# A recurrent attention block with a quantised gate: the first chunk's relayout tile to tile, two layer norms on another engine, and a new order of work in every body

## The chip, the cores and the metric

The kernel runs on 1 core of a Trainium2 chip, in fp32 throughout. Its engines work side by side and meet only at semaphores: TensorE (PE) multiplies matrices into PSUM banks, VectorE (DVE) and GpSimd (POOL) do arithmetic on tiles, ScalarE (ACT) evaluates functions and empties PSUM, and SyncE (SP) issues DMAs; ACT issues some too. Each engine takes its instructions strictly in the order in which they are written. The metric is the device time of one execution in microseconds (us).

## The reference

The input is x, 16 sequences of 256 steps with 128 features. It is layer-normed, then goes two ways. One way is a recurrent block, whose projections give eight sets per step:

```
q, k, v = silu(conv4(xn @ W_q)), ...            # causal, 4 taps; 16 heads of 8
q, k    = each head divided by its norm
upd, ret, cand = sigmoid(.), 1 - upd, silu(.)
per step t:
    vec = upd * rotate(blockdiag2x2(vec), angle_t) + ret * cand
    S   = alpha_t * S + beta_t * outer(k_t, v_t - S k_t)     # 8 x 8 per head
    read_t = S q_t
s = (concat(rmsnorm(reads), rmsnorm(vecs)) @ W_out + b_out) * sigmoid(og)
```

The other way is a gate, `g = silu(ffn(xn))`: a feed-forward of 128 to 352 and back (`silu(gate) * up`, then down), in which activations and weights are rounded to a 4-bit grid in blocks of 16. The output is `x + s * g`.

## The kernel before, in words

The 256 steps are cut into 8 chunks of 32 steps, c = 0 to 7. The projections work on tiles with features on the 128 partitions and 512 columns (16 sequences by 32 steps). The recurrence works with 16 sequences by 8 groups on the partitions, and on two steps at a time, so a chunk has 16 pairs. Between the two layouts every chunk is relaid through DRAM: a store that scatters the tile Z (`z_scratch`), and a load into the tile LB. SP does this in four parts: q and k (`store_qk`, `load_qk`, lines 331 and 347), v, the coefficients alpha and beta, and the rest, the rotation and the candidate (`store_rest`, `load_rest`). The outputs of the recurrence go back the same way: `relay_vec` (line 394) stores the vector states and loads them into OC, `store_reads` and `load_reads` do it for the reads.

The order of the work is written out by hand: each engine has a block with `before()` for the prologue, `body(ch, c)` once per chunk, and `after()`. Body c of an engine handles chunk c's recurrence, with pieces of the chunks around it: `nxt`, `nxt2`, `nxt3` are the chunks after it and `prv`, `prv2` those before.

- DVE's body runs 16 times `pair_step` (line 1237), the recurrence. In the middle of each pair `fill` places other DVE work by the pair's number m: `first_fill` for chunk 0, `middle_fill` (line 1364), `last_fill`. Such work is `h_mul` (line 1114, sigmoid-gated products of the feed-forward, which need ACT's `silu_gate`), `reads_reduce` (needs POOL's products PQ), `angle_round`, `inv_norms`, and the layer norm's `ln_stats`, `ln_aggregate`, `ln_inverse` (line 1080).
- POOL prepares the next chunk's keys (`prepb_norm`, `prepb_pair`), rounds the quantised tiles (`h_round`, line 525: long passes L502, L504 over 1408 elements), multiplies the state by the queries (`reads_odd`, `reads_even`, L537), and applies the gates.
- ACT evacuates projections, squares the relaid q and k for their norms (`squares`, line 832), applies the layer norm (`ln_normal`, line 734), and computes the rounding offsets (`h_offset`, `x_offset`), sigmoids and sines.
- PE makes the projections in seven turns on two alternating banks, `TURNS`: angle, candidate, q, k, v, update gate, alpha/beta. q, k and v are causal convolutions of four taps (L1476). It also makes the sums of squares (`sumsq`, L1514), the rotations (L1488), the feed-forward (`gate_up`, `down`), and the output gate (`out_gate`, line 1575), which shares a bank with the output sum (`sums_bank`).

In a middle body SP issues the load of the next chunk's rest first, then the inputs, then `relay_vec`, which waits for PE's and ACT's last use of OC (line 404), then q and k of the chunk after next. In the prologue the first X tiles come over ACT's queue; the 768 KB of convolution rows are broadcast to all partitions by a DMA and multiplied by the weights into `w_tap`.

## Time and profile before

| what | us |
|---|---|
| median of 3 runs (lowest, highest) | 559.42 (559.17, 562.2) |
| the profiled execution | 557.0 |
| its span on the core | 555.2 |
| DVE busy | 453.1 (82%) |
| PE busy | 378.2 (68%) |
| POOL busy | 361.2 (65%) |
| ACT busy | 232.3 (42%) |
| mean granted clock of PE, share of full speed | 0.774 |

Busy times overlap, so they do not add up to the span. Where one engine is busy for most of a stretch, the stretch can't be shorter than that engine's work; its idle time there, and what ends it, is what a reader looks for. Where an engine waits, the view names the instruction on another engine, or the DMA, that came last.

### The profile page before, as it was taken

The page shows a single profiled execution, that of the slowest core. Times are in us where ns is not written, and L with a number is a line of the kernel's source. Part 1 is how long each engine was busy: PE and PEld are TensorE (multiplying, and loading weights), DVE is VectorE, ACT ScalarE, POOL GpSimd, SP SyncE. Part 2 cuts the span into 40 slices and gives each one's busy share as a digit, 9 for nine tenths or more (in the row PEclk, how much of TensorE's full clock was granted, in tenths as well). Part 3 has the DMA queues.
Part 4 walks back from the last instruction along what each step waited for, and adds up shares of the span by engine and source line. Part 5 has one row for each costly group of instructions (what it writes and reads, how often), then busy time and mean ns, then how long its engine had stood idle before and what let it go on. Part 6 is the DMA issues. An engine that isn't in the chain of part 4 may idle for free.

```text
span 555.2 us, 5983 instructions
## 1 busy us (share of the span) xinstructions
PE 378.2 (68%) x1321; PEld 227.6 (41%) x1321; DVE 453.1 (82%) x1746; ACT 232.3 (42%) x427; POOL 361.2 (65%) x284
## 2 busy tenths in 40 slices
PE   0779559555974784687838796787748563783845
PEld 0334144243432532453534544563434252363634
DVE  3603998985899999878996899878978899999942
ACT  2545554763245622743345532742354224233411
POOL 2250166589759964699449974799439949933931
PEclk9999769978875898678965996688966755665655
DMA  5176517408241806066242906083333810301143
GB/s 159 38 117 127 93 27 152 77 2 172 36 82 39 166 33 115 0 120 138 32 81 52 181 24 113 5 140 95 52 62 69 169 20 1 95 1 20 38 94 77
DMA packets 205016, 43.24 MB, mean 78 GB/s; under 512 B 188274, under 2 KB 202674, under 8 KB 204980
## 3 DMA queue, kind: packets, MB, share of 16 engines
q1 hardware_dynamic: 202964, 41.94, 39.3%
q10 hardware_dynamic: 2016, 0.92, 0.6%
q8 instruction: 11, 0.18, 0.1%
q14 instruction: 25, 0.20, 0.1%
HBM read 23.45 MB, written 19.40 MB: 77 GB/s over the span
## 4 chain that ended last, share of the span: by engine, by line
DVE 23%; PE 22%; POOL 20%; ACT 9%; DMA 9%; issue 6%; SPq 0%; POOLq 0%; ACTq 0%; DVEq 0%
POOL PQ L537 10%; PE PJ L1476 9%; DMA z_scratch<-Z 5%; DMA LB<-z_scratch 3%; PE PJ L1488 3%; PE GATE_B L1514 3%; DVE MP L1250 3%; DVE S L1272 2%; DVE R L1158 2%; DVE D_B L1255 2%; DVE D_B L1262 2%; POOL Z L612 2%; PE UP_B L1541 2%; POOL HID L502 2%; POOL HID L504 2%
## 5 line engine op out<-in xcount | busy, mean ns | idle before, releaser
L1476 PE MATMUL PJ<-XC,w_tap 128*128 128x512 f32 x192 | 93.6, 634 | 17.0 <-ACT YA L799 15.8
L537 POOL TENSOR_TENSOR PQ<-S,Q 128x2048 f32<-128x2048 f32 (+4 forms) x25 | 73.5, 2971 | 3.5 <-DVE S L1280 3.4
L1476 PEld LDWEIGHTS PJ<-XC,w_tap 128*128 128x128 f32 x192 | 38.2, 202 | 66.5 <-issue 41.1
L1272 DVE SCALAR_TENSOR_TENSOR S<-S,GA,D_B 128x64 f32<-128x64 f32 x256 | 59.1, 272 | 0.0
L496 POOL TENSOR_TENSOR HID<-HID,h_s 128x1408 f32<-128x1408 f32 x8 | 20.7, 2589 | 58.3 <-DVE h_s L1098 58.3
L1213 DVE TENSOR_TENSOR VP<-LB,D_B 128x48 f32<-128x48 f32 x256 | 57.5, 225 | 0.0
L1250 DVE TENSOR_TENSOR MP<-S,K_B 128x256 f32<-128x256 f32 x128 | 53.5, 418 | 4.1
L1262 DVE TENSOR_TENSOR D_B<-K_B,DT 128x256 f32<-128x256 f32 x128 | 53.9, 421 | 1.0
L1514 PE MATMUL GATE_B<-SQ,ident 128*128 128x128 f32 x128 | 26.7, 393 | 40.9 <-ACT SQ L837 40.9
L502 POOL TENSOR_TENSOR HID<-HM,HID 128x1408 f32<-128x1408 f32 x8 | 25.3, 3162 | 44.2 <-ACT HM L749 44.2
L1255 DVE TENSOR_REDUCE D_B<-MP 128x32 f32<-128x256 f32 x128 | 53.4, 417 | 0.0
L1220 DVE TENSOR_REDUCE D_B<-VP 128x16 f32<-128x48 f32 x256 | 51.4, 201 | 0.0
L1514 PEld LDWEIGHTS GATE_B<-SQ,ident 128*128 128x128 f32 x128 | 24.8, 296 | 47.9 <-ACT SQ L837 47.7
L1488 PE MATMUL PJ<-YA,w_rot 128*128 128x512 f32 x32 | 26.7, 980 | 24.3 <-ACT RET L819 24.3
L1158 DVE TENSOR_REDUCE R<-PQ 128x256 f32<-128x2048 f32 (+5 forms) x18 | 38.9, 2162 | 5.2 <-POOL PQ L537 3.5
L785 ACT ACTIVATE Z<-PJ,conv_bias 128x512 f32<-128x512 f32 (+1 forms) x24 | 16.5, 686 | 61.0 <-PE PJ L1476 61.0
L1479 PE MATMUL PJ<-XNT,w_all 128*128 128x512 f32 (+1 forms) x64 | 36.6, 687 | 3.7 <-ACT XC L771 3.3
L1280 DVE TENSOR_TENSOR S<-S,D_B 128x128 f32<-128x128 f32 x128 | 36.6, 286 | 0.0
L1541 PE MATMUL UP_B<-w_gu,XQT 128*128 128x352 f32 x64 | 29.1, 541 | 9.1 <-DVE HID L1119 9.1
L1538 PE MATMUL GATE_B<-w_gu,XQT 128*128 128x352 f32 x64 | 29.7, 552 | 3.9 <-ACT SG L867 3.4
L1571 PE MATMUL O_B<-w_dn,HQT 128*128 128x128 f32 (+1 forms) x192 | 31.5, 310 | 0.0
L1119 DVE TENSOR_TENSOR HID<-SG,UP_B 128x352 f32<-128x352 f32 x32 | 16.5, 514 | 17.7 <-ACT SG L867 17.7
(200 smaller groups left out, 924.1 us busy)
## 6 DMA issues: line engine op xcount, KB each, us to landing
z_scratch<-Z SPq DMA_DIRECT2D x8, 768.0 KB, 7.2
LB<-z_scratch SPq DMA_DIRECT2D x8, 768.0 KB, 5.4
z_scratch<-Z SPq DMA_DIRECT2D x8, 512.0 KB, 5.7
LB<-z_scratch SPq DMA_DIRECT2D x8, 512.0 KB, 4.8
OC<-reads_scratch SPq DMA_DIRECT2D x16, 256.0 KB, 3.3
z_scratch<-Z SPq DMA_DIRECT2D x8, 256.0 KB, 5.2
LB<-z_scratch SPq DMA_DIRECT2D x8, 256.0 KB, 4.9
reads_scratch<-VH SPq DMA_DIRECT2D x8, 256.0 KB, 2.5
```

The source lines that it names most:

```text
L537: g.tensor_tensor(PQ[x][:, m0:m1, :, 0:HD].rearrange("q m (h j) i -> q (m h) j i", j=HD), S[:, slot:slot + n].rearrange("q m h j i -> q (m ...
L1158: ins = v.tensor_reduce(R[:, x, m0:m1, :].rearrange("q m l -> q (m l)"), PQ[x][:, m0:m1, :, :].rearrange("q m l i -> q (m l) i"), AX.X, ADD)
L1213: v.tensor_tensor(VP[:, :, :].rearrange("q (g e) f -> q g e f", e=2), LB[p][:, :, 3:6, t].rearrange("q (g e) f -> q g e f", e=2), bcast(VR ...
L1220: v.tensor_reduce(VR[:, slot, :, 0:2], VP[:, :, :].rearrange("q (g e) f -> q g e f", e=2), AX.X, ADD)\
L1250: v.tensor_tensor(MP[:, :, :, :, :], bcast(S[:, slot], 1, 2), bcast(keys[:, 0:2, :].rearrange("q x (h i) -> q x h i", i=HD), 3, HD), MUL). ...
L1255: v.tensor_reduce(PD.rearrange("q l x -> q x l"), MP[:, :, :, :, :].rearrange("q x h j i -> q x (h j) i"), AX.X, ADD).then_inc(s["pred"], 1)
L1262: v.tensor_tensor(OP.rearrange("q x (h j i) -> q x h j i", j=HD, i=HD), bcast(keys[:, 2:4, :].rearrange("q x (h i) -> q x h i", i=HD), 3, HD),
L1272: ins = v.scalar_tensor_tensor(S[:, new, hl].rearrange("q j i -> q (j i)"), S[:, slot, hl].rearrange("q j i -> q (j i)"), GA[p][:, hl, m:m ...
L1476: ins = mm(o, w_tap[:, u - 3, j, :], XC[:, :, j:j + CT], start=(j == 0), stop=(j == TAPS - 1))
L1488: mm(PJ[f][:, :], w_rot[:, f].rearrange("q g e -> q (g e)"), YA[:, :], start=True, stop=True)\
L1514: ins = mm(SS.rearrange("q (h t) -> q h t", h=2), ident[:, :], SQ[:, :, :].rearrange("q (h i) t -> q h i t", i=HD)[:, :, i, :], start=(i = ...
L1541: mm(UP_B[:, 0:F], XQT[:, t * 128:(t + 1) * 128], w_gu[:, 1, :], start=True, stop=True)\
```

## The change

Chunk 0 is relaid directly from tile to tile: for q and k, and for the rest, 16 transfers each (one per sequence), split between SP and ACT. v of chunk 0 still goes over DRAM. The tile Z becomes three tiles, with a sequence's columns together, so that one piece of a DRAM store is 256 or 384 bytes instead of 128. The layer norm of chunks 0 and 1 is applied by DVE. In the prologue X comes on both queues, the convolution rows come once and are spread over the partitions by three matmuls with a row of ones, and small first activations load ACT's tables ahead of use. PE's turns begin with q and k, and projections read XC. In every body SP stores and loads q and k ahead of the vector outputs' load; PE, ACT, DVE and POOL have the new orders that the diff shows. The output sum uses the bank UP_B. In the tail the last chunk's mean squares are made on DVE.

```diff
-            return PJ[1] if c == NC - 2 else GATE_B if c == NC - 1 else O_B
+            return PJ[1] if c == NC - 2 else GATE_B if c == NC - 1 else UP_B
...
+        def relay_qk(eng, b0, b1):
+            eng.wait_ge(s["pj_evac"], 3)
+            for b in range(b0, b1):
+                eng.dma_start(LB[0][b * HH:(b + 1) * HH, :, 0:2, :].rearrange("q l n t -> q l (n t)"),
+                              ZQ[:, b].rearrange("c n t -> c (n t)")).then_inc(lb_qk[0], 16)
...
-                store_qk((0, 0))
+                load_x((0, 1))
+                load_x((1, 0))
+                relay_qk(sp, 0, 11)
                 store_v((0, 0))
-                load_qk((0, 0))
                 load_v((0, 0))
-                store_rest((0, 0))
-                load_rest((0, 0))
+                relay_rest(sp, 0, 10)
...
+            def mean_squares_last(ch):
+                v.scalar_tensor_tensor(RS[:, :], flat, 1.0 / HD, flat, MUL, MUL).then_inc(s["last_sq"], 1)
...
+                v.tensor_reduce(rq[:, :], RS[:, :].rearrange("q (n j) -> q n j", j=HD), AX.X, ADD).then_inc(s["last_sum"], 1)
...
+                if m in (1, 3, 5, 7):
+                    h_mul(ch, (1, 3, 5, 7).index(m))
...
-                elif m == 3:
                     reads_reduce(prv, 1)
-                elif m == 4 and has(c, 2):
-                    angle_round(nxt2)
+                elif m == 4:
+                    reads_reduce(prv, 0)
                 elif m == 5:
                     pair_dots(nxt)
-                if m in (1, 4, 6, 7):
-                    h_mul(ch, (1, 4, 6, 7).index(m))
-                if m == 6:
-                    reads_reduce(prv, 0)
+                elif m == 6 and has(c, 2):
+                    angle_round(nxt2)
...
-                elif m == 3:
+                elif m == 2:
+                    angle_round(nxt)
+                elif m == 4:
                     ln_inverse(nxt2)
...
-                if m in (8, 9, 10, 12):
-                    h_mul(ch, (8, 9, 10, 12).index(m))
+                if m in (9, 10, 12, 13):
+                    h_mul(ch, (9, 10, 12, 13).index(m))
...
-            TURNS = ((1, W_ANG), (2, W_CAND), (3, -1), (4, -1), (5, -1), (6, W_UG), (7, W_AB))
+            TURNS = ((1, -1), (2, -1), (3, W_ANG), (4, -1), (5, W_CAND), (6, W_UG), (7, W_AB))
...
                 if c > 2:
-                    pe.wait_ge(s["sm"], c - 1)
+                    pe.wait_ge(s["v2"], c - 2)
                 mm(O_B[:, :], ones_row[:, :], bog_row[:, :], start=True, stop=False)
...
                     if has(c, 2):
-                        sine(nxt2)
                         evac_qkv(nxt2, 2)
+                        evac_cand(nxt2)
                     if has(c, -2):
                         vec_square(prv2)
                     reads_square(prv)
+                    if has(c, 2):
+                        sine(nxt2)
```

SP's issues in a middle body, from the vector outputs on. `reads_scratch<-VH` and `OC<-reads_scratch` are the vectors' store and load, the tiles Z, ZQ, ZV, ZR hold the projections. Before:

```order
L399 DMA reads_scratch<-VH 128x512
L405 DMA OC<-reads_scratch 128x16x32
L336 DMA z_scratch<-Z 256x16x32
L344 DMA z_scratch<-Z 128x16x32
L352 DMA LB<-z_scratch 128x16x64
L412 DMA reads_scratch<-RO 128x512
L420 DMA OC<-reads_scratch 128x16x32
L369 DMA ab_scratch<-AB 32x16x32
L377 DMA z_scratch<-Z 384x16x32
```

and now:

```order
L418 DMA reads_scratch<-VH 128x512
L354 DMA qk_scratch<-ZQ 128x16x64
L362 DMA LB<-qk_scratch 128x16x64
L370 DMA v_scratch<-ZV 128x16x32
L426 DMA OC<-reads_scratch 128x16x32
L433 DMA reads_scratch<-RO 128x512
L441 DMA OC<-reads_scratch 128x16x32
L403 DMA ab_scratch<-AB 32x16x32
L386 DMA z_scratch<-ZR 128x16x96
```

The store and load of q and k (256 rows of pieces before, 128 by 16 by 64 now) stand between the vector outputs' store and its load, instead of behind both.

PE's instructions in the first middle body, from the first gate matmul on; `w_tap` marks a convolution turn (q, k or v), `w_all` one of the other projections. Before:

```order
L1538 MATMUL GATE_B<-w_gu,XQT 128x352
L1541 MATMUL UP_B<-w_gu,XQT 128x352
L1479 MATMUL PJ<-XNT,w_all 128x512 x2
L1476 MATMUL PJ<-XC,w_tap 128x512 x4
L1538 MATMUL GATE_B<-w_gu,XQT 128x352
L1541 MATMUL UP_B<-w_gu,XQT 128x352
L1476 MATMUL PJ<-XC,w_tap 128x512 x4
L1538 MATMUL GATE_B<-w_gu,XQT 128x352
L1541 MATMUL UP_B<-w_gu,XQT 128x352
L1476 MATMUL PJ<-XC,w_tap 128x512 x4
L1527 MATMUL T_B<-RS,ident 128x64 x8
L1479 MATMUL PJ<-XNT,w_all 128x512
```

and now:

```order
L1609 MATMUL GATE_B<-w_gu,XQT 128x352
L1614 MATMUL UP_B<-w_gu,XQT 128x352
L1547 MATMUL PJ<-XC,w_tap 128x512 x4
L1609 MATMUL GATE_B<-w_gu,XQT 128x352
L1614 MATMUL UP_B<-w_gu,XQT 128x352
L1547 MATMUL PJ<-XC,w_tap 128x512 x4
L1550 MATMUL PJ<-XC,w_all 128x512
L1609 MATMUL GATE_B<-w_gu,XQT 128x352
L1614 MATMUL UP_B<-w_gu,XQT 128x352
L1547 MATMUL PJ<-XC,w_tap 128x512 x4
L1550 MATMUL PJ<-XC,w_all 128x512 x2
L1550 MATMUL PJ<-XC,w_all 32x512
```

The convolutions of q and k are the first two projections of the stretch, the angle follows them, and the update gate and alpha/beta come ahead of the reads' mean squares (`T_B<-RS`).

ACT's instructions in the prologue where the first chunk's q, k and v are evacuated (`Z<-PJ`, `ZQ<-PJ`, `ZV<-PJ`). Before:

```order
L792 ACTIVATE CAND<-PJ,b_all 128x512
L807 ACTIVATE YA<-YA 128x512
L784 ACTIVATE Z<-PJ,conv_bias 128x16 x3
L785 ACTIVATE Z<-PJ,conv_bias 128x16x29
L784 ACTIVATE Z<-PJ,conv_bias 128x16 x3
L785 ACTIVATE Z<-PJ,conv_bias 128x16x29
L784 ACTIVATE Z<-PJ,conv_bias 128x16 x3
L785 ACTIVATE Z<-PJ,conv_bias 128x16x29
```

and now:

```order
L823 ACTIVATE ZQ<-PJ,conv_bias 128x16 x3
L824 ACTIVATE ZQ<-PJ,conv_bias 128x16x29
L823 ACTIVATE ZQ<-PJ,conv_bias 128x16 x3
L824 ACTIVATE ZQ<-PJ,conv_bias 128x16x29
L840 ACTIVATE YA<-PJ,ang_bias 128x512
L245 DMA LB<-ZQ 8x16x64 x5
L823 ACTIVATE ZV<-PJ,conv_bias 128x16 x3
L824 ACTIVATE ZV<-PJ,conv_bias 128x16x29
```

q and k come ahead of the candidate and the sine (`YA<-YA`), and five of the sixteen small transfers are issued by ACT behind them.

## Rows read from the trace of the kernel before

**Rows 1.** The page: its first line, the span.

```profile
span 555.2 us, 5983 instructions
```

**Rows 2.** Busy time by stretch: bounds, length, PE, PEld, DVE, ACT, POOL (count), PE clock, DMA.

```profile
...
0.00:57.84 57.84, 38.17 (x109) 17.71 (x109) 21.83 (x68) 26.95 (x50) 15.07 (x24) 1.00 0.57 112
57.84:113.46 55.62, 34.42 (x97) 17.62 (x96) 51.09 (x222) 31.41 (x49) 28.85 (x29) 0.81 0.45 81
113.46:180.33 66.87, 45.88 (x157) 26.81 (x158) 55.82 (x212) 27.30 (x51) 54.52 (x38) 0.77 0.36 68
180.33:235.96 55.63, 38.03 (x152) 24.17 (x151) 53.30 (x214) 25.51 (x49) 38.64 (x31) 0.85 0.42 79
235.96:298.41 62.45, 45.02 (x165) 26.75 (x165) 53.83 (x214) 27.26 (x51) 45.51 (x36) 0.80 0.44 83
298.41:358.89 60.48, 47.73 (x165) 28.64 (x165) 53.75 (x214) 27.27 (x51) 45.47 (x36) 0.78 0.45 85
358.89:421.37 62.48, 46.45 (x166) 26.71 (x165) 52.61 (x203) 26.12 (x47) 45.50 (x36) 0.80 0.41 78
421.37:476.93 55.56, 33.54 (x118) 22.13 (x118) 51.83 (x202) 17.00 (x31) 47.67 (x39) 0.59 0.35 69
```

**Rows 3.** Waits, whole span: engine, line, releaser; us in total, times, longest.

```profile
...
DVE HID L1119 <- ACT SG L867: 17.7, 11, 3.4
...
DVE SM L1192 <- PE O_B L1600: 11.0, 4, 4.4
```

**Rows 4.** The chain that ended last in 270 to 307 us: start, length, what.

```profile
...
274.54 5.96 DMA z_scratch<-Z
...
280.52 4.74 DMA LB<-z_scratch
```

**Rows 5.** ACT in order of time, body 3: start, length, instruction, [idle before, releaser].

```profile
...
266.16 0.69 ACT L785 ACTIVATE Z<-PJ,conv_bias 128x512 f32<-128x512 f32 x1 [2.97 <-PE PJ L1476]
...
285.28 1.06 ACT L837 ACTIVATE SQ<-LB 128x1024 f32<-128x1024 f32 x1 [6.58 <-DMA LB<-z_scratch]
```

**Rows 6.** Waits of SP's queue, whole span.

```profile
...
SPq L404 <- PE T_B L1619: 99.2, 6, 19.5
```

**Rows 7.** PE in order of time, prologue and body 0.

```profile
...
16.17 3.75 PE L1479 MATMUL PJ<-XNT,w_all 128*128 128x512 f32 x4 [1.85 <-ACT XC L771]
...
83.62 0.75 PE L1538 MATMUL GATE_B<-w_gu,XQT 128*128 128x352 f32 x2
...
84.80 3.60 PE L1476 MATMUL PJ<-XC,w_tap 128*128 128x512 f32 x8
```

**Rows 8.** Instructions on the tile ln_sd: count, ns least/median/longest, first and last start.

```profile
...
L1085 DVE SCALAR_TENSOR_TENSOR ln_sd<-ln_mv,ln_sd x8: 164/165/2601, 11.2 to 344.7; 128x4 f32<-128x4 f32 x8
```

**Rows 9.** ACT in order of time, prologue and body 0.

```profile
...
13.12 1.77 ACTq L727 DMA_DIRECT2D X<-hidden_in  x4
...
29.38 0.67 ACT L785 ACTIVATE Z<-PJ,conv_bias 128x464 f32<-128x464 f32 x1
...
45.85 1.05 ACT L837 ACTIVATE SQ<-LB 128x1024 f32<-128x1024 f32 x1
...
61.40 0.63 ACT L807 ACTIVATE YA<-YA 128x512 f32<-128x512 f32 x1 [3.16 <-POOL YA L599]
```

**Rows 10.** DVE in order of time, end of the prologue and body 1.

```profile
...
57.84 0.69 DVE L1235 COPY K_B<-KK 128x512 f32<-128x512 f32 x1
...
138.16 0.71 DVE L1140 TENSOR_SCALAR YN<-YA 128x512 f32<-128x512 f32 x1 [3.56 <-ACT YA L799]
...
146.38 0.52 DVE L1119 TENSOR_TENSOR HID<-SG,UP_B 128x352 f32<-128x352 f32 x1 [1.84 <-ACT SG L867]
```

**Rows 11.** PE in order of time, tail.

```profile
...
536.51 3.68 PE L1527 MATMUL T_B<-RS,ident 128*128 128x64 f32 x16
```

**Rows 12.** SP's issues in order of time, prologue.

```profile
...
43.09 3.17 SPq L386 DMA_DIRECT2D ABL<-ab_scratch  x1
```

More of the change, by code:

```diff
@@ L28 @@
 PREP = 15
+RELAY = 16 * NB
 def build(nc, hidden, wcols, bcols, conv_rows, conv_cols, wblk, wffn_gate, wffn_up, wffn_down,
-          wout, rmsm_col, rmsv_col, b_og, b_out, out, zscr, abscr, rscr):
+          wout, rmsm_col, rmsv_col, b_og, b_out, out, qkscr, vscr, zscr, abscr, rscr):
     fp32, i32 = mybir.dt.float32, mybir.dt.int32
@@ new lines, in load_rest, with store_ab @@
+            def load_rest(ch):
+                (k, p), c = ch, num(ch)
+                sp.wait_ge(z_st, 16 * c)
+                if c > 1:
+                    sp.wait_ge(s["vec"], CT * (c - 1))
+                sp.dma_start(LB[p][:, :, 3:6, :].rearrange("q l n t -> q l (n t)"),
+                             zscr[p].rearrange("b (h l) n t -> (b h) l (n t)", l=LO)).then_inc(lb_in[p], 16)
+            def store_ab(ch):
+                (k, p), c = ch, num(ch)
+                sp.wait_ge(s["pj_evac"], 8 * c + 8)
+                if past(k):
+                    sp.wait_ge(ab_in[p], 16 * k)
@@ L474, in body @@
                 if has(c, 2):
+                    store_ab(nxt2)
                     store_rest(nxt2)
-                if has(c, -2) and c != NC - 1:
+                if has(c, -2):
                     store_out(sp, prv2, range(4))
+                if c == NC - 1:
+                    load_residual(prv)
+                    load_residual(ch)
             def after():
                 last = (NC // 2 - 1, 1)
-                relay_vec(last)
+                store_vec(last)
+                load_vec(last)
                 store_reads(last)
@@ L896, in reads_sqrt, with last_sqrt @@
                 a.activation(rq[:, :], RM, ACT.Sqrt, bias=eps[:, 2:3]).then_inc(s["rms_sd"], 1)
+            def last_sqrt():
+                act.wait_ge(s["last_sum"], 1)
+                a.activation(rq[:, :], rq[:, :], ACT.Sqrt, bias=eps[:, 2:3]).then_inc(s["rms_sd"], 1)
             def vec_square(ch):
@@ L1052, in after @@
                 last, last2 = (NC // 2 - 1, 1), (NC // 2 - 1, 0)
-                reads_square(last)
-                reads_sqrt(last)
+                last_sqrt()
                 vec_scale(last2)
@@ L1177, in reads_norm_last, with ln_normal @@
                                     MUL).then_inc(s["reads"], 1)
+            def mean_squares_last(ch):
+                c = num(ch)
+                dve.wait_ge(s["rd_red"], 2 * c + 2)
+                flat = R[:, :, :, :].rearrange("q x m l -> q (x m l)")
+                v.scalar_tensor_tensor(RS[:, :], flat, 1.0 / HD, flat, MUL, MUL).then_inc(s["last_sq"], 1)
+                dve.wait_ge(s["last_sq"], 1)
+                dve.wait_ge(s["reads"], 6 * c)
+                v.tensor_reduce(rq[:, :], RS[:, :].rearrange("q (n j) -> q n j", j=HD), AX.X, ADD).then_inc(s["last_sum"], 1)
+            def ln_normal(ch):
+                (k, p), c = ch, num(ch)
+                dve.wait_ge(s["ln_rstd"], 2 * c + 2)
+                for t in range(NG):
+                    v.tensor_scalar(XN[p][:, t, :], X[:, t, :], ln_sd[p][:, t, 1:2], ln_sd[p][:, t, 2:3], MUL, ADD)\
+                        .then_inc(s["xn_ready"], 1)
             def vec_inv(ch):
@@ L1389, in middle_fill @@
                     vec_inv(prv2)
-                elif m == 11:
-                    if has(c, 3):
-                        ln_inverse(nxt3)
+                elif m == 11 and has(c, 3):
+                    ln_inverse(nxt3)
                 elif m == 12:
@@ L1433, in after @@
                 reads_reduce(last, 0, EARLY, NM)
+                mean_squares_last(last)
                 vec_inv(last2)
@@ L1479, in project @@
                     ins = mm(PJ[u % 2][0:w, :].rearrange("q (b t) -> q b t", t=CT), w_all[:, col:col + w],
-                             XNT[p][:, :, :], start=True, stop=True)
+                             XC[:, :, BACK:], start=True, stop=True)
                 ins.then_inc(s["pj_done"], 1)
@@ L1538, in gate_up @@
                 mm(GATE_B[:, 0:F], XQT[:, t * 128:(t + 1) * 128], w_gu[:, 0, :], start=True, stop=True)
+                if t == 0 and c > 2:
+                    pe.wait_ge(s["sm"], c - 1)
                 if past(NG * c + t):
@@ L1680, in body @@
                     if has(c, 2):
-                        for n in range(3):
-                            project(nxt2, *TURNS[n])
+                        project(nxt2, *TURNS[0])
                     gate_up(ch, 2)
                     if has(c, 2):
-                        project(nxt2, *TURNS[3])
+                        project(nxt2, *TURNS[1])
+                        project(nxt2, *TURNS[2])
                     gate_up(ch, 3)
                     if has(c, 2):
+                        project(nxt2, *TURNS[3])
                         project(nxt2, *TURNS[4])
+                        project(nxt2, *TURNS[5])
+                        project(nxt2, *TURNS[6])
                     if has(c, -2):
@@ L1716, in after @@
                 last = (NC // 2 - 1, 1)
-                reads_meansq(last)
                 final_vec(last)
```

379 lines of the change are left out of this document (201 added, 178 removed).

## The prediction

> **What bounds the kernel now.** I read the page's busy times first: the span is 555.2 us [rows 1]. Then the busy time of each engine body by body [rows 2]: the reader is to see that in each body VectorE (DVE) is busy for nearly the whole length and no other engine is. Length minus DVE busy, the idle time of the recurrence, is 36.0 us before the first body (57.84 - 21.83), 4.5 in body 0, 11.1 in body 1, 2.3 in body 2, 8.6 in 3, 6.7 in 4, 9.9 in 5 and 3.7 in 6. A change that leaves the DVE's work as it is can win only these. So the next question is what DVE waits for in them. The list of waits says it: the gate products for the sigmoid on ScalarE (ACT), 17.7 us in 11 waits, and the sum of outputs for TensorE (PE), 11.0 us in 4 [rows 3]. Both stand at the end of a loop that goes through the DMA queue, and the chain of waits in body 3 shows its start: the store of q and k to DRAM (5.96 us), the load back (4.74 us) [rows 4], and ACT's squares, which waited 6.58 us for it [rows 5]. That chain was not late because the data was late: k left ACT at 266.85 (266.16 + 0.69), but the store began at 274.54 [rows 4, 5]. SP stood in between on the load of the vector outputs (line 404), on which it waits 99.2 us in 6 times [rows 6]. Behind ACT's squares in ACT's order stand the rounding offset of the gate products, the layer norm, the gates, and through PE's rotations and out_gate the next body's first sigmoid. This is the wait the DVE feels.
>
> **The change, part by part.**
>
> *Bodies 2 to 6.* SP stores q and k right after the vector store and takes the blocking load of the vector outputs last; what is now queued behind that load's wait is only the reads' store and load, alpha/beta and the rest store, which the body needs at its end. The store can start at 266.85 instead of 274.54, 7.7 us earlier, and that alone covers the 6.58 of ACT's wait [rows 4, 5]. PE also projects q and k first in its seven turns, two turns earlier than before (one conv turn is 3.60 us [rows 7]), so there is some slack above it. The pieces of q and k in DRAM become twice as long and half as many, which I count at nothing because the transfer is then covered; uncovered it would give at most the 5.96 of the store.
>
> What is late next? With the squares on time, ACT reaches the offset of the gate products sooner, POOL's long rounding passes begin sooner, and they meet a DVE instruction they met only once before: the fill of pair 11 writes four numbers per partition from two operands, takes 164 to 165 ns in seven of eight cases, and 2601 ns in the one that fell beside POOL's pass [rows 8]. By my count of the new order this meeting happens in bodies 2, 3 and 4, where that fill exists (chunks up to c+3 = 7): 2.60 - 0.17 = 2.43 us each. The ends are nothing and 2.43 in each; I take 2.43, the one row there is. Here the Trainium skill, "SBUF — State Buffer", section "SBUF: two separate sides", says that DVE and GpSimd share one port pair, held exclusively for a whole instruction by a DVE operation with two SBUF inputs or by a GpSimd one that reads SBUF. By that rule the meeting costs the rest of POOL's instruction each time, and the row of 2601 ns agrees; if the row were a chance, the sum would be 7.3 us less.
>
> The gate products themselves go to pairs 1, 3, 5, 7, the output sum leaves the O bank, so out_gate need not wait for that sum. From the layer-norm aggregate of one body to the next body's first sigmoid I count about 22 us of ACT, PE and POOL work, and the DVE's own way to its first gate product is as long. I therefore let that wait vanish, but with no slack: rival A. For the small gaps left I take 0.8 us per body (an estimate between nothing and the 2.3 us of body 2, the least of the middle bodies before). So the idle becomes 0.8 + 2.4 = 3.2 in bodies 2 to 4 and 0.8 in 5 and 6. Against before: +0.9, -5.4, -3.5, -9.1, -2.9, together -20.0 us. Body 7 has no such work and stays.
>
> *Prologue.* Two gains. First, q and k leave ACT sooner: before, k's first evacuation ended at 30.05 (29.38 + 0.67) [rows 9]. After, X comes on two queues ahead of the weights and DVE normalises instead of ACT; I count 5.0 us for this, and the projections of the angle and the candidate (3.75 us [rows 7]) with the waits between turns, 6.2 in all, now lie behind q and k. That gives 18.9. Second, the relay: before, from 30.05 to ACT's squares at 45.85 is 15.8 us [rows 9]; after it is eleven issues on SP at 0.44 (four X issues took 1.77 [rows 9]), 4.9 us, and one landing, for which I take the 4.74 of the load [rows 4]: 9.6. So 11.2 + 6.2 = 17.4 us less, and the first body's first copy moves from 57.84 [rows 10] to about 40.4. The other sixteen transfers go out on both queues beside this, and v still goes over DRAM with nothing waiting for it yet.
>
> On these small transfers the Trainium skill speaks against the change: "DMA: Bandwidth & Descriptors", section "Why a DMA increments its semaphore by 16 and not by 1", says that a transfer runs on the largest number of engines up to 16 that divides the slowest dimension of both sides. A destination of 8 partitions would then use 8 engines, and the data part would last twice as long; no run before shows such a transfer. By it the first body starts at most 4.7 us later, and the sum rises by at most as much.
>
> *Bodies 0 and 1.* Most of the 17.4 is not kept. Body 0 runs a chain of its own: from ACT's sine for chunk 1 at 61.40 to the first gate matmul at 83.62 [rows 7, 9] are 22.2 us through ACT, PE and POOL. The sine now comes at 52 to 58 (the angle's rounding moves from the first pair to the third, at 3.2 us a pair, 51.09/16 [rows 2]); the middle, 55.2, plus 22.2 is 77.4, and the two conv turns of chunk 2 that PE now takes ahead of it are 7.2 us (two of 3.60 [rows 7]). PE has idle time there that hides some; I leave 1.7 of it and get 79.1, 4.5 earlier than before. The ends are 77.4 and 84.6. From there on the body's gate products move to pairs 9 to 13 and h_scale to 14, one pair (3.2 us) later than before with the recurrence that much ahead, so POOL's reads products of body 1 come only 1 to 3.5 us earlier; I take 2.2. In body 1 the waits of 3.56 and 1.84 us [rows 10] are the angle's and the sigmoid's, which come earlier by the new turns: 5.4 goes. The reads' reduction at pair 2 instead of 3 meets POOL one pair sooner: 2.7 of the 3.2 comes back. Sum: -2.2 - 5.4 + 2.7 = -4.9 us at the start of body 2. The ends: -1 (nothing but the least of the chain) and -17.4 (the whole lead is carried).
>
> *Tail.* The last chunk's mean squares leave PE's 3.68 us [rows 11] for two DVE instructions over 512 elements; the nearest row is 0.69 for such a copy [rows 10]. 3.7 - 1.4 = -2.3 us, between -3 and, if POOL holds up one of the two as in [rows 8], 0.
>
> *Sum.* 555.2 - 4.9 - 20.0 - 2.3 = 528.0 us of span, with the 1.8 us that lie outside it 529.8, against 557.0 of the profiled execution. The median of the runs shown, 559.42, lies 2.4 above that execution, so the forecast is 532 us.
>
> **The rivals.** *A, the loop keeps holding.* The first gate product of each body is still late, since the way to it has no slack and PE's granted clock in bodies 0 to 5 is 0.77 to 0.85 [rows 2], so any step may be slower. Price: about 3 us (the longest such wait before was 3.4 [rows 3]) in five bodies, 15 us: 547. For it: the same two waits recur in every body before. Against: the 7.7 us that SP lost are a plain queueing loss, and PE has few waits of its own on that path.
>
> *B, more is won.* The lead of the prologue is carried by 12 of 17.4 us, or the meetings with POOL do not occur: 532 - 7 to 532 - 7 - 13, so 512 to 525. For it: in body 0 POOL is busy only 28.85 of 55.62 and ACT 31.41 [rows 2]. Against: body 0's chain is serial, and low shares are what a serial chain shows.
>
> *C, slower.* The small transfers do not overlap: each occupies its queue until it lands. The longest small issue in the prologue is 3.17 us [rows 12]. At that price eleven cost 34.9 instead of 4.9 and SP's ten of the rest 31.7 instead of 4.4; 57 us later, less some 10 of slack between the two, the first body would start near 88. If bodies 0 and 1 keep the idle they had (15.6), body 2 starts at 88 + 51.1 + 55.8 + 15.6 = 210.5 instead of my 175.4, +35: 567. It decides from about 3.0 us per transfer. For it: nothing before shows such a queue of transfers; against: the four X issues of 0.44 went out back to back.
>
> *D, it does nothing*, because the stores are early but the loads still wait: 557 to 561. Against: the 7.7 us.
>
> **How the numbers follow.** Forecast 0.52, A 0.22, B 0.18, C 0.05, D 0.03. About 0.5%, 2.8 us, is what a measurement can tell from no change. Faster by more than that: forecast, A, B: 0.92; within: 0.03; slower: 0.05. The forecast's own range is 524 (no meetings, 7.3 less) to 541 (the least lead, 3.9 more, no gain in the tail, 2.3, and gaps of 1.3 in place of 0.8 in five bodies, 2.5). With half of B and most of A the range that leaves out 2 in 10 is 512 to 549.
>
> **What would show it.** Right: ACT's squares without a wait for their load in bodies 2 to 6; SP's store of q and k within a microsecond of k's evacuation; DVE idle near 3 us in bodies 2 to 4 and near 1 in 5 and 6; a slow four-element DVE instruction at pair 11; the first body's copy near 40 us and body 2's start near 175; no PE mean squares in the tail. Wrong: the first gate product of each body still waiting for the sigmoid by 2 to 3 us (A); body 2 starting before 168 (B); SP's small issues of 3 us each (C). The largest weight lies on the loop in bodies 3 to 5, 18 of the 27 us; if its waits come back elsewhere, the forecast fails there.

## The result, and the profile after

The changed kernel takes 532.95 us (median of 4 runs, 530.52 to 534.1) against 559.29: a ratio of 0.9513 with a 95% interval of 0.9467 to 0.956. The forecast was 532. The profiled execution took 532.92 us, its span is 531.1, so 1.8 us lie outside again.

The page's busy times (share of the span, instructions):

```profile
...
PE 378.3 (71%) x1311; PEld 226.6 (43%) x1311; DVE 463.9 (87%) x1756; ACT 229.8 (43%) x420; POOL 362.6 (68%) x284
```

DVE's share rises from 82% to 87% while the span falls from 555.2 [rows 1]. The windows of the kernel after, cut at the first instruction of each body, columns as in [rows 2]:

```profile
...
0.00:47.68 47.68, 37.28 (x88) 16.35 (x89) 25.83 (x76) 20.65 (x37) 15.49 (x24) 0.96 0.43 83
47.68:114.79 67.11, 44.97 (x124) 22.01 (x122) 50.82 (x223) 33.24 (x54) 28.15 (x28) 0.83 0.33 74
114.79:180.00 65.21, 44.68 (x157) 26.79 (x158) 55.45 (x211) 29.41 (x53) 55.40 (x38) 0.81 0.31 70
180.00:236.47 56.47, 42.29 (x161) 25.80 (x160) 55.67 (x213) 26.85 (x50) 43.66 (x35) 0.84 0.38 88
236.47:293.01 56.54, 45.29 (x170) 27.88 (x170) 55.75 (x214) 28.04 (x52) 44.89 (x35) 0.80 0.39 91
293.01:349.50 56.49, 43.76 (x163) 26.96 (x162) 55.70 (x213) 26.92 (x51) 45.31 (x36) 0.79 0.40 92
349.50:402.35 52.85, 43.67 (x158) 27.56 (x157) 52.06 (x204) 25.39 (x46) 44.20 (x35) 0.78 0.36 86
402.35:455.65 53.30, 35.16 (x124) 21.85 (x122) 51.87 (x202) 19.31 (x35) 45.49 (x36) 0.63 0.29 67
```

Length minus DVE busy is what to read: bodies 2 to 5 now have 0.8 us of it and body 6 has 1.4, where [rows 2] had 2.3, 8.6, 6.7, 9.9 and 3.7. Bodies 2 to 6 together take 275.65 us (455.65 - 180.00) in place of 296.60 (476.93 - 180.33). But body 2 starts at 180.00, and before it started at 180.33: prologue and bodies 0 and 1 together give nothing. Body 0 has 16.3 us of idle in place of 4.5, body 1 9.8 in place of 11.1.

The list of waits (us in total, times, longest) shows the same thing. The waits of [rows 3] are gone: the output sum does not appear, the gate products have 2.6 us left. What leads now is the layer norm's root; the first body also waits once for the direct relay.

```profile
...
DVE ln_sd L1130 <- ACT ln_sd L768: 11.8, 4, 5.5
...
DVE K_B L1300 <- DMA LB<-ZR: 4.3, 1, 4.3
...
DVE HID L1166 <- ACT SG L908: 2.6, 3, 1.9
```

Eleven of the 11.8 us for the root are two waits, and both stand in body 0:

```profile
...
67.36 0.18 DVE L1130 RECIPROCAL ln_sd<-ln_sd 128x4 f32<-128x4 f32 x1 [5.50 <-ACT ln_sd L768]
...
113.11 0.18 DVE L1130 RECIPROCAL ln_sd<-ln_sd 128x4 f32<-128x4 f32 x1 [5.54 <-ACT ln_sd L768]
```

Body 4 by ACT, in order of time, answers to [rows 5]: the squares follow their predecessor without a wait.

```profile
...
311.54 0.69 ACT L824 ACTIVATE ZQ<-PJ,conv_bias 128x512 f32<-128x512 f32 x1 [2.35 <-PE PJ L1547]
...
330.05 0.30 ACT L768 ACTIVATE ln_sd<-ln_mv,eps 128x4 f32<-128x4 f32 x1 [5.07 <-DVE ln_mv L1125]
...
330.45 1.04 ACT L878 ACTIVATE SQ<-LB 128x1024 f32<-128x1024 f32 x1
```

and SP's issues there: the store of q and k goes out at 312.25, at once behind k's evacuation (311.54 + 0.69), and the vectors' load comes after it.

```profile
...
312.25 0.39 SPq L354 DMA_DIRECT2D qk_scratch<-ZQ  x1
315.56 0.52 SPq L362 DMA_DIRECT2D LB<-qk_scratch  x1
...
323.93 0.36 SPq L426 DMA_DIRECT2D OC<-reads_scratch  x1
```

The four-element instruction that met POOL once before [rows 8] has a median of 1378 ns and thus stands at 2.6 us in four of eight cases (bodies 1 to 4):

```profile
...
L1132 DVE SCALAR_TENSOR_TENSOR ln_sd<-ln_mv,ln_sd x8: 165/1378/2603, 5.4 to 334.9; 128x4 f32<-128x4 f32 x8
```

Such a held instruction counts as busy. So the time that it costs stands in DVE's busy time and not in its idle time: of the 10.8 us by which DVE is busier than before, 7.3 are the three cases more (2.43 each).

### The profile page after: what moved, and what is told of

The parts are those of the page before. It is cut to its first block, busy times and chain, and to the rows that moved or that the text cites. A ratio compares the mean times of both kernels' runs of the same rounds, so it can differ in the third digit from the quotient of the medians.

```text
span 531.1 us, 6001 instructions
## 1 busy us (share of the span) xinstructions
PE 378.3 (71%) x1311; PEld 226.6 (43%) x1311; DVE 463.9 (87%) x1756; ACT 229.8 (43%) x420; POOL 362.6 (68%) x284
## 4 chain that ended last, share of the span: by engine, by line
DVE 57%; PE 14%; POOL 12%; ACT 7%; issue 6%; DMA 2%; SPq 1%; ACTq 1%; DVEq 0%; POOLq 0%
DVE MP L1315 7%; DVE R L1206 6%; DVE S L1337 6%; DVE D_B L1320 6%; DVE D_B L1327 5%; DVE VP L1278 4%; DVE D_B L1285 3%; POOL PQ L566 3%; PE PJ L1547 3%; DVE S L1345 3%; DVE D_B L1139 2%; PE PJ L1559 2%; DVE ln_sd L1132 2%; DVE HID L1166 2%; PE GATE_B L1585 1%
## 5 line engine op out<-in xcount | busy, mean ns | idle before, releaser
L1585 PE MATMUL GATE_B<-SQ,ident 128*128 128x128 f32 x128 | 28.3, 410 | 27.5 <-ACT SQ L878 27.5
L1585 PEld LDWEIGHTS GATE_B<-SQ,ident 128*128 128x128 f32 x128 | 26.1, 311 | 29.9 <-ACT SQ L878 29.9
L908 ACT ACTIVATE SG<-GATE_B 128x352 f32<-128x352 f32 x32 | 14.8, 461 | 44.1 <-PE UP_B L1614 43.9
L1550 PE MATMUL PJ<-XC,w_all 128*128 128x512 f32 (+1 forms) x64 | 32.5, 604 | 0.6 <-ACT ZV L824 0.6
L1632 PE MATMUL T_B<-ident,HID 128*128 128x128 f32 (+1 forms) x96 | 20.9, 338 | 16.4 <-ACT HQT L916 10.8
```

The source lines that it names most:

```text
L1585: ins = mm(SS.rearrange("q (h t) -> q h t", h=2), ident[:, :], SQ[:, :, :].rearrange("q (h i) t -> q h i t", i=HD)[:, :, i, :], start=(i = ...
```

## The experiments

All ratios are to the kernel before, timed beside each run on the same chip. Its median there was 556.36 us for sp_back, sp_fwd, dram0 and nolock, 558.32 for after_ref, angle, hfirst and three, and 559.9 for the last three, so runs are compared by their ratios and not by their medians. The kernel after was run a second time, beside angle, hfirst and three (after_ref). "Start" is DVE's first copy of a body in the profiled execution; span and starts are of one execution each.

| run | median us | ratio | 95% | span | start 0 | start 2 | start 7 |
|---|---|---|---|---|---|---|---|
| before | 559.29 | 1 | | 555.2 | 57.84 | 180.33 | 476.93 |
| after | 532.95 | 0.9513 | 0.9467 to 0.956 | 531.1 | 47.68 | 180.00 | 455.65 |
| sp_back | 537.46 | 0.963 | 0.9585 to 0.9676 | 537.7 | 45.95 | 179.19 | 461.25 |
| sp_fwd | 539.44 | 0.966 | 0.962 to 0.97 | 536.4 | 57.88 | 180.15 | 458.54 |
| dram0 | 528.93 | 0.9485 | 0.9448 to 0.9523 | 526.6 | 42.48 | 174.88 | 449.70 |
| nolock | 524.96 | 0.9411 | 0.937 to 0.9452 | 523.9 | 47.22 | 177.49 | 447.46 |
| after_ref | 533.34 | 0.9533 | 0.9496 to 0.9569 | 532.2 | 46.77 | 180.45 | 455.36 |
| angle | 528.84 | 0.9462 | 0.9425 to 0.9498 | 527.2 | 44.07 | 174.48 | 450.19 |
| hfirst | 529.67 | 0.9478 | 0.9441 to 0.9515 | 526.9 | 44.53 | 175.84 | 451.38 |
| three | 518.07 | 0.9269 | 0.9229 to 0.9309 | 518.7 | 43.33 | 171.46 | 441.91 |
| four | 516.20 | 0.9223 | 0.9189 to 0.9257 | 513.8 | 42.71 | 168.30 | 438.35 |
| five | 516.83 | 0.924 | 0.9211 to 0.9268 | 516.8 | 42.95 | 169.01 | 441.36 |
| tailback | 534.86 | 0.955 | 0.9521 to 0.958 | 531.3 | 43.51 | 178.14 | 453.28 |

**sp_fwd: SP's order alone, in the kernel before.**

`relay_vec` is split into its store and its load, and the load goes behind the store and load of q and k:

```diff
...
-                    relay_vec(prv)
+                    store_vec(prv)
                 if has(c, 2):
                     store_qk(nxt2)
-                    store_v(nxt2)
                     load_qk(nxt2)
+                    store_v(nxt2)
+                if has(c, -1):
+                    load_vec(prv)
...
```

> The kernel before (559.29 us) with only this one part of the change: SP stores and loads q and k (and stores v) behind the vector outputs' store and ahead of their load. Theory 2, the place of the load was the loss: the store of q and k can start 7.7 us earlier, the 6.58 us wait of ACT's squares goes, and bodies 3 to 6 fall to the DVE's work: 16 to 20 us less, less up to 7 us for the slow four-element DVE instruction that then meets POOL in bodies 2 to 4: 540 to 547 us. Rival, that the new turns of PE, the other bank and the faster transfers are needed as well: 552 to 558 us.

539.44 us; the ratio of 0.966 is 540.3 of 559.29: theory 2's range, at its lower end, and far from the rival's 552. Bodies 2 to 6 take 278.39 us (458.54 - 180.15), 18.2 less than before, of the 20.95 that the whole change wins there. ACT's squares in body 3 no longer wait:

```profile
...
274.56 1.04 ACT L840 ACTIVATE SQ<-LB 128x1024 f32<-128x1024 f32 x1
```

For this wait the place of one blocking load was enough. The other bank for the output sum was not part of it, and DVE's wait for that sum is gone all the same. The slow four-element instruction now takes 2.6 us in bodies 1 to 4 here too, as in the kernel after. So the time understates what the order does: DVE's idle time in bodies 2 to 6 falls from 31.3 us [rows 2] to 6.4 (278.39 - 271.97), and 6.6 us of that come back as busy time.

```profile
...
sum 278.39, PE 205.61 PEld 124.47 DVE 271.97 ACT 122.71 POOL 223.30; mean PE 41.12 PEld 24.89 DVE 54.39 ACT 24.54 POOL 44.66
```

**sp_back: SP's order undone, in the kernel after.**

```diff
                     store_vec(prv)
+                    load_vec(prv)
                 if has(c, 2):
                     store_qk(nxt2)
...
-                    load_vec(prv)
                     store_reads(prv)
```

> The changed kernel (532.95 us) with one edit: in each body SP issues the blocking load of the vector outputs right behind their store again, ahead of the store of q and k. Theory 1, slack from several sides: in the changed kernel's body 4 the load of q and k has landed near 320 and ACT squares it at 330.45. With the edit the store waits until the vectors' load can be issued, at 323.9, and with the changed kernel's 3.3 us store and 4.1 us load it lands near 332, 1 to 2 us late, inside the 3 us that the first gate product has to spare; so the time stays within 531 to 537 us. Theory 2, as the prediction had it: the place of this load is what bodies 2 to 6 gained by, and putting it back returns most of the 20 us: 548 to 553 us.

Neither number came. The ratio is 0.963, 1.0 to 1.2% above the kernel after, 5.4 to 6.5 us; bodies 2 to 6 take 282.06 us (461.25 - 179.19), 6.4 more. By the time theory 1 was right that most stays, and wrong that all does. But the time hides half of what the order is worth. DVE's idle time in these bodies is 17.5 us (282.06 - 264.53), where the kernel after has 4.6: 12.9 more. DVE is at the same time 6.5 us less busy (264.53 against 271.05, the sum of the five rows above), because POOL's pass now begins later and the slow instruction meets it in body 1 alone.

```profile
...
sum 282.06, PE 206.91 PEld 129.12 DVE 264.53 ACT 125.95 POOL 223.30; mean PE 41.38 PEld 25.82 DVE 52.91 ACT 25.19 POOL 44.66
```

SP's issues in body 4, where this store is slowest, show what the old place costs: the store of q and k goes out half a microsecond behind the vectors' load and lands at 329.10, 5.7 us later. The median of these stores is 4.2 us here and 3.3 in the kernel after.

```profile
...
322.88 0.39 SPq L426 DMA_DIRECT2D OC<-reads_scratch  x1
323.37 0.95 SPq L354 DMA_DIRECT2D qk_scratch<-ZQ  x1
329.10 0.52 SPq L362 DMA_DIRECT2D LB<-qk_scratch  x1
```

ACT's squares then wait 3.56 us:

```profile
...
333.07 1.06 ACT L878 ACTIVATE SQ<-LB 128x1024 f32<-128x1024 f32 x1 [3.56 <-DMA LB<-qk_scratch]
```

In bodies 2 to 5 together they wait 12.4 us, against 25.4 in the kernel before and nothing in the kernel after. So the order is nearly sufficient but not necessary: alone it takes 24.9 of the 26.7 us of idle time away that the whole change does, and all the other parts without it take 13.8.

Why these other parts help is shown in part only. Counted from the starts of bodies 2 to 5, ACT's squares come 18.9 us earlier in sp_back than before (the four bodies together). For 10.1 us of that the store goes out earlier, because the vectors' load in front of it is released earlier; which of the new orders does this no run separates. For 8.8 us less time passes from the store to the squares, where the transfers are shorter. Of the kernel after, SP's stores (KB each, median us to landing) are

```profile
...
z_scratch<-ZR SPq DMA_DIRECT2D x7, 768.0 KB, 4.2
...
qk_scratch<-ZQ SPq DMA_DIRECT2D x7, 512.0 KB, 3.3
```

and of the kernel before, with pieces of 128 bytes in place of 256 and 384,

```profile
...
z_scratch<-Z SPq DMA_DIRECT2D x8, 768.0 KB, 7.2
...
z_scratch<-Z SPq DMA_DIRECT2D x8, 512.0 KB, 5.7
```

In the kernel before the store of q and k follows the vectors' load at once, so a part of its 5.7 us can be that load's. sp_fwd has the old pieces and the new place:

```profile
...
z_scratch<-Z SPq DMA_DIRECT2D x8, 512.0 KB, 5.4
```

**dram0: the first chunk over DRAM, as all others.**

```diff
...
-                relay_qk(sp, 0, 11)
+                store_qk((0, 0))
+                load_qk((0, 0))
                 store_v((0, 0))
                 load_v((0, 0))
-                relay_rest(sp, 0, 10)
+                store_rest((0, 0))
+                load_rest((0, 0))
...
-                relay_qk(act, 11, NB)
...
-                relay_rest(act, 10, NB)
```

> The changed kernel with the first chunk's q, k and rest relaid through DRAM by one store and one load each on SP (as all other chunks are), in place of the 32 small tile-to-tile transfers on SP and ACT. Theory 1, the small transfers are no gain: q and k are evacuated at 22.2; store 3.3 and load 4.1 land at 30, before ACT is ready for the squares at 32.0; the rest is stored at 33.8 and landed near 43.5 to 44, where the direct relay landed at 47.7; ACT is free of 8.4 us of issues, and the chain of body 0 starts 3 to 5 us earlier: 527 to 531 us. Theory 2, the direct relay is a gain: 6 to 10 us later first body, 533 to 543 us.

528.93 us; the span is 4.5 us below the kernel after's, and body 2 starts at 174.88. In time the interval overlaps that of the kernel after, so a gain is not certain; but theory 2's 6 to 10 us for the direct relay are excluded. The first body starts without a wait:

```profile
...
42.48 0.69 DVE L1300 COPY K_B<-KK 128x512 f32<-128x512 f32 x1
```

because one store and one load of the rest, issued at 32.80 and 37.20, have landed by then. In the kernel after, the sixteen transfers are still being issued at 41, and the wait ends at 47.66.

```profile
...
32.80 0.36 SPq L386 DMA_DIRECT2D z_scratch<-ZR  x1
37.20 0.53 SPq L394 DMA_DIRECT2D LB<-z_scratch  x1
```

From the first body on nothing else differs: bodies 0 and 1 take 132.4 us here and 132.3 in the kernel after. The whole 5.2 us of earlier start arrives at body 2.

**nolock: the four-element product without a second tile operand.**

```diff
-                v.scalar_tensor_tensor(ln_sd[p][:, :, 2], ln_mv[p][:, :, 0], -1.0, ln_sd[p][:, :, 1], MUL, MUL)\
-                    .then_inc(s["ln_rstd"], 1)
+                for t in range(NG):
+                    ins = v.tensor_scalar(ln_sd[p][:, t, 2:3], ln_mv[p][:, t, 0:1], ln_sd[p][:, t, 1:2], -1.0, MUL, MUL)
+                ins.then_inc(s["ln_rstd"], 1)
```

> The changed kernel with the layer norm's four-element product of mean and inverse deviation made by four one-element instructions with a scalar operand in place of one instruction with two tile operands. Theory 1, the 2.6 us of this instruction in bodies 1 to 4 are time that it stands blocked while POOL's long pass runs, because it reads two tiles: 2.60 less 4 x 0.15 = 2.0 us in each of three or four bodies, 6 to 8 us less: 525 to 527 us. Rival, the DVE is held there for another reason (a semaphore, the place): the time stays at 531 to 534 us and another instruction beside it is slow.

524.96 us, 0.9411: 5.7 to 6.8 us less than the kernel after by the ratios, 7.2 us of span, theory 1. The gain lies in bodies 1 to 4, where the instruction was slow: they are 2.4, 2.0, 1.2 and 1.7 us shorter. None of the 32 instructions takes over 214 ns, though they stand in the same places beside POOL's pass:

```profile
...
L1133 DVE TENSOR_SCALAR ln_sd<-ln_mv,ln_sd x32: 202/204/214, 5.4 to 329.9; 128x1 f32<-128x1 f32 x32
```

In the kernel after, the slow instruction ends when POOL's pass ends, here in body 4 at 337.51 and 337.48:

```profile
...
334.33 3.15 POOL L531 TENSOR_TENSOR HID<-HM,HID 128x1408 f32<-128x1408 f32 x1 [1.46 <-ACT HM L785]
...
334.92 2.59 DVE L1132 SCALAR_TENSOR_TENSOR ln_sd<-ln_mv,ln_sd 128x4 f32<-128x4 f32 x1
```

The Trainium skill, "SBUF — State Buffer", section "SBUF: two separate sides", says that the port pair which DVE and GpSimd share goes to one of them for a whole instruction, where the DVE operation has two SBUF inputs and the GpSimd one reads SBUF. These rows and this run agree with it. That an operation with one tile and a scalar operand of one value per partition runs on beside the pass is what this run shows.

**after_ref: the kernel after once more.**

> The changed kernel itself, unedited, once more, so that the runs of this call can be set against it on the same chip. Both theories: the same as on record, a ratio to the kernel before of 0.947 to 0.956 and a span near 531 us.

0.9533 and a span of 532.2, as expected. Its first body starts at 46.77, where the first run had 47.68. Seven profiled kernels with the same direct relay start between 43.51 and 47.68, and all of them wait for it, 1.6 to 4.3 us. So a difference of a few us between two of these kernels is read from body 0's start on.

**angle: POOL's angle ahead of the key preparation in body 0.**

```diff
+                    angle_rest(nxt2)
                     prepb_pair(pool, g.tensor_tensor, nxt)
-                    angle_rest(nxt2)
                     h_scaled(ch)
```

> The changed kernel with one edit in body 0: POOL finishes chunk 2's angle ahead of the pair part of chunk 1's key preparation again, as the kernel before does. Theory 1, body 0 is set by the chain through ACT, and this edit's order is a part of what ate the prologue's lead: ACT waited 3.17 us for POOL's angle at 100.86 and then runs to the rounding offset at 112.99 without rest, so this offset comes 3 us earlier and body 2 starts 2 to 4 us earlier: 2 to 4 us less than the changed kernel. Rival, body 0 is set by something else (DVE's fills): no change, within 1 us.

528.84 us, 0.7% below after_ref, though the intervals touch. From the start of body 0 to that of body 2 are 130.4 us. The four executions that leave these bodies as they are (after, after_ref, dram0, tailback) have 132.3 to 134.6, so it is 1.9 to 4.2 us less: theory 1. The rounding offset comes 63.4 us after the body's start, not 65.3 to 67.6:

```profile
...
107.43 1.36 ACT L783 ACTIVATE HM<-HID 128x1408 f32<-128x1408 f32 x1
```

This offset is the row to watch. From it to body 2's first copy are 67.0 us, within 0.05, in all seven kernels whose layer norm product is the changed kernel's (after, after_ref, sp_back, dram0, tailback, angle, hfirst), and 65.0 in nolock, three and four. So body 2's start follows the chain through ACT in body 0; an earlier start of body 0 counts only as far as it makes this offset earlier.

**hfirst: ACT's rounding offset ahead of the output gate in body 0.**

```diff
                     evac_rotations(nxt2)
-                    out_gate(nxt)
                     ln_sqrt(nxt3)
                     h_offset(ch)
+                    out_gate(nxt)
```

> The changed kernel with one edit in body 0: ACT computes the layer norm's root and the rounding offset of the gate products ahead of the evacuation of chunk 1's output gate, for which it waited 1.85 us. Theory 1 (the chain through ACT sets body 0): the offset comes 2 to 2.5 us earlier, and body 2 starts 1.5 to 2.5 us earlier. Rival (DVE's fills set it): within 1 us of the changed kernel.

529.67 us; bodies 0 and 1 take 131.3 us, 1.0 to 3.3 less than those four executions. Alone this is hardly outside their scatter. The offset stands 64.3 us behind its body's start, where they have 65.3 to 67.6:

```profile
...
108.80 1.36 ACT L783 ACTIVATE HM<-HID 128x1408 f32<-128x1408 f32 x1
```

**three, four and five: the edits together.** Three is dram0, nolock and angle; four adds hfirst; five adds this:

```diff
                     x_scale(nxt)
-                    reads_reduce(prv, 1)
+                    if c > 1:
+                        reads_reduce(prv, 1)
                 elif m == 4:
-                    reads_reduce(prv, 0)
+                    reads_reduce(prv, 0 if c > 1 else 1)
...
                 elif m == 6 and has(c, 2):
+                    if c == 1:
+                        reads_reduce(prv, 0)
                     angle_round(nxt2)
```

> Three edits together: the first chunk relaid through DRAM, the four one-element instructions in place of the blocked one, and POOL's angle ahead in body 0. If their gains lie in different places they add: 4.5 + 7.2 + 3 us from the changed kernel's span of 531.1, so a span of 515 to 518 us. If the second and third overlap in body 1, 518 to 521 us.

518.07 us and a span of 518.7: just outside the range for edits that add, and in that for an overlap in body 1. But the overlap is not what is missing. Bodies 0 and 1 take 128.1 us, 4.2 less than in the kernel after, and angle's 1.9 and nolock's 2.0 against the same execution make 3.9. The stretch from body 7 on is 1.3 us longer, which no edit touches (tailback tells why it scatters).

> The three edits of the run before and, as the fourth, ACT's rounding offset ahead of the output gate in body 0. If the chain through ACT still sets body 0: 1 to 2.5 us below the span of 518.7, and about 516 us timed. If with the angle moved something else sets body 0: within 1 us of it.

516.20 us and a span of 513.8, which is 4.9 less than with three edits and more than either expectation. Bodies 0 and 1 take 125.6 us (168.30 - 42.71), 2.5 less; the other 2.4 lie in the first start and behind body 2, where the edit has no part. With the scattering relay out of the way the fourth edit shows, and the chain through ACT still sets body 0. In time the intervals of three and four overlap. This kernel beats before and after: 0.9223 of the kernel before.

> The four edits and a fifth: in body 1 alone DVE reduces the reads' products at pairs 4 and 6 in place of 2 and 4, where it waited 4.5 us for POOL's product. If that wait only stood in the way of pairs that could run: 3 to 4.5 us below the run with four edits, a span of 512 to 514 us. Rival, POOL and ACT set body 1, and the wait comes back at a later place: within 1 us of the run with four edits.

516.83 us, body 1 takes 64.0 us in place of 63.4: the rival. The 4.5 us of the expectation stand in the kernel after and in run three; in run four DVE waited only 2.6 us at this place (total, times, longest):

```profile
...
DVE R L1207 <- POOL PQ L568: 2.6, 1, 2.6
```

In run five this wait is gone, and two others of together 2.6 us stand in its place:

```profile
...
DVE HID L1167 <- ACT SG L910: 1.5, 2, 1.3
...
DVE CQ L1179 <- POOL PR L295: 1.1, 1, 1.1
```

**tailback: the last mean squares on ACT and PE again.**

```diff
-                mean_squares_last(last)
...
-                last_sqrt()
+                reads_square(last)
+                reads_sqrt(last)
...
+                reads_meansq(last)
                 final_vec(last)
```

> The changed kernel with the last chunk's mean squares made by ACT and PE again, as in the kernel before. By the term of the prediction: 2.3 us longer, a span near 533.5 us, and the stretch from body 7's first instruction to the end 2 to 3 us longer. Rival, the tail is set by the vector outputs' way through DRAM and PE: no change, within 0.5 us in that stretch.

The ratio, 0.955, is not told from the 0.9513 and 0.9533 of the kernel after. The stretch from body 7 on is 78.0 us (531.3 - 453.28), but 75.45 and 76.84 in the two executions of the kernel after and 75.4 to 77.0 in all ten with the new tail: 1.0 to 2.6 us. What scatters there is the last wait for PE, behind the mean squares (3.6 to 5.1 us). The sharp row is DVE's reciprocal of the reads' root. It comes 63.65 us behind body 7's start in tailback, as in the kernel before, and 61.15 in the kernel after: 2.5 us, the term of the prediction.

```profile
...
516.93 0.55 DVE L1215 RECIPROCAL rq<-rq 128x64 f32<-128x64 f32 x1 [4.69 <-ACT rq L937]
```

```profile
...
516.80 0.55 DVE L1214 RECIPROCAL rq<-rq 128x64 f32<-128x64 f32 x1 [0.33 <-ACT rq L941]
```

PE's group is back,

```profile
...
512.87 3.68 PE L1598 MATMUL T_B<-RS,ident 128*128 128x64 f32 x16 [6.36 <-ACT RS L930]
```

where the kernel after has two instructions on DVE, the square and, behind it, the sum (0.69 us):

```profile
...
514.58 1.09 DVE L1232 SCALAR_TENSOR_TENSOR RS<-R 128x512 f32<-128x512 f32 x1
```

## Why the prediction was right, and where it was wrong

The largest term and its mechanism were right, and so were the slow instruction and the tail. The start of body 2 was wrong by 4.6 us, and that the number came out all the same is in good part luck, as the sum below shows.

**Bodies 2 to 6**, forecast -20.0, measured -20.95. By body the forecast was +0.9, -5.4, -3.5, -9.1, -2.9, measured are +0.8, -5.9, -4.0, -9.6, -2.3. sp_fwd shows that the step named as the cause, SP's order, does 18.2 of it alone, and that ACT's squares then no longer wait. The larger pieces, which I counted at nothing, and all other parts together add 2.7 to that. The order and the slow instruction belong together, as the prediction had it: in sp_back the waits come back and the instruction is fast. The gaps of 0.8 us had no row behind them; that just 0.8 was measured in four bodies is luck.

**The slow instruction**, forecast 2.43 us each in bodies 2 to 4: it came there, and nolock shows what it costs. I had looked for it in DVE's idle time (near 3 us); it stands in the busy time.

**The tail**, forecast -2.3: tailback shows 2.5 at the row that the change moves. End to end it is 1.3 to 2.8 us between the 78.27 before and the ten executions with the new tail.

**Prologue**, the step that failed: body 0 at 40.4, measured 47.68. These rows of the kernel after show how (the last three of the first group belong to bodies 0 and 1, below):

```profile
...
21.49 0.67 ACT L824 ACTIVATE ZQ<-PJ,conv_bias 128x464 f32<-128x464 f32 x1
...
35.64 4.43 ACTq L253 DMA_DIRECT2D LB<-ZR  x6
...
58.38 0.63 ACT L848 ACTIVATE YA<-YA 128x512 f32<-128x512 f32 x1 [1.49 <-POOL YA L628]
...
100.86 0.63 ACT L848 ACTIVATE YA<-YA 128x512 f32<-128x512 f32 x1 [3.17 <-POOL YA L628]
...
112.99 1.36 ACT L783 ACTIVATE HM<-HID 128x1408 f32<-128x1408 f32 x1
```

```profile
...
22.18 7.73 SPq L245 DMA_DIRECT2D LB<-ZQ  x11
...
33.84 7.36 SPq L253 DMA_DIRECT2D LB<-ZR  x10
```

```profile
...
47.68 0.69 DVE L1300 COPY K_B<-KK 128x512 f32<-128x512 f32 x1 [4.29 <-DMA LB<-ZR]
```

and, from the chain that ended last:

```profile
...
40.48 7.18 DMA LB<-ZR
```

k left ACT at 22.2, not 18.9. An issue of the relay cost SP 0.70 us (7.73 / 11) and ACT 0.74 (4.43 / 6), where I took the 0.44 of an X load [rows 9]. And the transfers of the rest, which I let go "beside this" at no price, are the ones that end last: the last of them is issued at 40.48 and lands 7.18 us later, and DVE waits 4.29 us for them. That is the larger part of the 7.3 us. Whether such a transfer ran on half as many engines, which I had priced at up to 4.7 us, no trace here shows.

dram0 is the check: without the direct relay body 0 starts at 42.48 and body 2 at 174.88, where the forecast had 40.4 and 175.4. So the direct relay is not where the earlier start comes from. It lies in the other parts of the prologue (q and k first, X on two queues, the layer norm on DVE, the convolution rows), which no run separates.

**Bodies 0 and 1**, forecast -4.9 at the start of body 2, measured -0.3. From body 0's start to ACT's rounding offset were 52.0 us before and are 65.3 now. These 13.3 more eat the 10.2 us of earlier start; behind the offset 3.5 us are won. The offset before:

```profile
...
109.81 1.36 ACT L747 ACTIVATE HM<-HID 128x1408 f32<-128x1408 f32 x1
```

Of the 13.3, the sine takes 7.1: it comes 10.7 us behind the start, not 3.6. I had that, and more of it (14.8). From sine to gate take 4.4: they are 26.6 us, because the two convolutions ahead of the gate were hidden only in part, and I had left 1.7 for them. The first gate matmul so came at 85.02 and not at 79.1, later than before by 1.4:

```profile
...
85.02 0.75 PE L1609 MATMUL GATE_B<-w_gu,XQT 128*128 128x352 f32 x2
```

The last 1.8 lie behind the gate. I had given no price to POOL's angle behind the key preparation, which ACT waits for at 100.86; angle shows 1.9 to 4.2 us for it. In body 1 the two waits of together 5.4 us went as forecast and the reads' wait grew by 1.9 for my 2.7, but a wait for ACT's norms (sr) grew by 2.2, which I had not priced. That body 0 is set by the chain through ACT, and not by DVE, was right: DVE's 10 us of lead at its start became 11.8 us more idle.

**The sum** then was 528.0 of span for 531.1 measured: body 2 was put 4.6 too early, and bodies 2 to 6 gave 1.0 more than forecast and the tail 0.5. I had added 2.4 us, because the median of before lies that far above its profiled execution; the profiled execution after lies at its median. That hid most of the miss, by luck; whether the 2.4 us are more than scatter, no run tells. Two figures of the working have no source: the middle of 52 and 58 is 55.0 and not 55.2, and the 13 us at rival B's lower end are not explained.

Rival C did not come: the small transfers overlap, ten issues took 7.36 us on SP, and a queue did not hold one until it landed. What it had right is that each costs its queue an issue, at 0.7 us and not 3. A and B did not come.

## What to carry to other kernels

Where an engine waits for data, ask first what stood ahead of it in the queue that brought them: here one blocking load ahead of a store cost 18 us, and moving it was a change of order alone. A lead won in a prologue is kept only if the next stage's chain does not grow by the same change: here that chain became 13.3 us longer and ate a lead of 10.2, while the further 5.2 us of lead in dram0, with the chain as it was, arrived whole. Find the row that the later start follows at a constant distance (ACT's offset here) and price every edit by that row. An instruction of four elements can take 2.6 us beside another engine's long one, if it reads two tiles; look at the longest case and not at the mean. Removing one wait can bring such an instruction out or hide it, so a time alone does not tell what an edit was worth.

## What the runs showed of the hardware that was not expected

Thirty-two transfers of 32 and 48 KB from tile to tile were slower than one store and one load through DRAM. Each cost its queue an issue of 0.70 to 0.74 us, and in the kernel after the last one landed 7.18 us behind its issue. From SP's first issue of the rest to the first body's copy are 11.1 to 13.8 us in the seven kernels with the direct relay, and 9.7 in all four with the way through DRAM, where that copy does not wait for the load. Pieces of 256 in place of 128 bytes shortened a store of 512 KB from 5.4 us (sp_fwd) to 3.3, and 384 in place of 128 one of 768 KB from 7.2 to 4.2. Right behind the vectors' load the 3.3 became 4.2 in the median and 5.7 at most (sp_back).
